# A graph layer on one core: statistics of 24 node groups computed in the edge stage, their bias added on VectorE

### What does this kernel compute?

```python
h = jnp.maximum(_layernorm(x), 0.0)
xn = layernorm(h, g1, b1)
msg = relu(xn[src] + edge_attr)
aggr = segment_sum(msg, dst, num_segments=50000)
t = (1.0 + eps_gin) * xn + aggr
t = relu(t @ Wg1 + bg1) @ Wg2 + bg2
h2 = h + t
f = gelu(layernorm(h2, g2, b2) @ Wf1 + bf1) @ Wf2 + bf2
out = x + h2 + f
```

### Which lines change?

For the first 24 groups the statistics of both norms are computed by VectorE and ScalarE in the edge stage, three groups behind each of eight edge steps, the last group first, so that the x rows of groups 5 to 0 stay in their buffers. SyncE issues the loads of x for it in threes, each three once a set number of scatter steps has landed (4, 5, 7, 9, 10, 12, 14 and 15). All their reciprocal roots are then taken at once by a square root on ScalarE and four operations on VectorE. In the node stage these groups have no statistics on VectorE and no power for the first two norms on GpSimd; groups 6 to 23 have their x loaded a second time. Their bias bg2 is not added by the matmul but by an addition to `h` on VectorE, behind `zT_lo`. `hT_hi` and `hT_lo` take over the memory of `same`.

```diff
+        READY = 24
+        READY_LOADS_AT = 4
+        READY_BEHIND = {15: 3, 16: 3, 17: 3, 18: 3, 19: 3, 20: 3, 21: 3, 22: 3}
...
-        hT_hi = sb("hT_hi", [P, SPLIT, ROWS], f32r)
-        hT_lo = sb("hT_lo", [P, SPLIT, ROWS], f32r)
+        hT_hi, hT_lo = same[0], same[1]
...
+        def is_ready(g):
+            return g.low < READY
+        def ready_turn(r):
+            return group(READY - 1 - r)
+        def ready_steps(period, stage):
+            r = 0
+            for t in range(-2, STEPS):
+                period(*(t + k if 0 <= t + k < STEPS else None for k in (2, 1, 0)))
+                for r in range(r, r + READY_BEHIND.get(t, 0)):
+                    stage(r)
+                r += t in READY_BEHIND
...
# SyncE
-            for q in range(XN):
-                load_x(group(q))
+            for r in range(READY):
+                if r >= XN:
+                    sp.wait_ge(r_raw1, r - XN + 1)
+                    sp.wait_ge(r_u, r - XN + 1)
+                if r % 3 == 0:
+                    sp.wait_ge(scattered, 16 * TILES * (READY_LOADS_AT + 5 * (r // 3) // 3))
+                g = ready_turn(r)
+                sp.dma_start(xn[g.slot(XN)][:, :, :], rows_of(x, g)).then_inc(x_in[g.slot(XN)], 16)
...
# GpSimd
-                if norm:
+                if norm and not is_ready(norm):
                     g = norm
-                    pool.wait_ge(n_var2, g.done())
+                    pool.wait_ge(n_var2, own(g))
...
# ScalarE, behind the edge steps
-            edge_turns(edge_period)
+            def ready_u(r):
+                g = ready_turn(r)
+                act.wait_ge(r_neg, r + 1)
+                if r >= 2:
+                    act.wait_ge(r_raw2, r - 1)
+                for j in range(TILES):
+                    last_u = nc.scalar.activation(u[g.slot(2)][:, j, :], xn[g.slot(XN)][:, j, :], ACT.Relu, bias=neg_all[:, g.low, j:j + 1])
+                last_u.then_inc(r_u, 1)
+            ready_steps(edge_period, ready_u)
+            act.wait_ge(r_var, READY)
+            nc.scalar.activation(root_all[:, :, :], var_all[:, :, :], ACT.Sqrt).then_inc(r_root, 1)
...
# VectorE, behind the edge steps: ready_stat(r) is bn_stats and bn_aggr of x, neg and var, each part
# followed by the same part of u of the group before (ready_u_stat, ready_u_aggr, ready_u_var)
-            edge_turns(edge_period)
+            def ready_stat(r):
+                g = ready_turn(r)
+                dve.wait_ge(x_in[g.slot(XN)], 16 * (r // XN + 1))
+                for j in range(TILES):
+                    last_raw = nc.vector.bn_stats(raw1[:, j, :], xn[g.slot(XN)][:, j, :])
+                last_raw.then_inc(r_raw1, 1)
+                if r >= 1:
+                    ready_u_stat(r - 1)
...
+            ready_steps(edge_period, ready_stat)
+            ready_u_stat(READY - 1)
+            ready_u_aggr(READY - 1)
+            ready_u_var(READY - 1)
...
# VectorE, node stage
-                if norm:
+                if norm and not is_ready(norm):
                     dve.wait_ge(n_u, norm.done())
                     for j in range(TILES):
                         last_raw = nc.vector.bn_stats(raw2[:, j, :], u[norm.slot(2)][:, j, :])
...
+                if gin and is_ready(gin):
+                    dve.wait_ge(n_h, gin.done())
+                    h_flat = h[gin.slot(2)][:, :, :].rearrange("p j f -> p (j f)")
+                    nc.vector.tensor_tensor(h_flat, h_flat, bg2_tiles[:, :], ALU.add).then_inc(n_hb, 1)
...
-                if mean:
+                if mean and not is_ready(mean):
...
# TensorE
-                    nc.tensor.matmul(ps_g[:, :], ones[:, :], bg2_parts[:, :], start=True, stop=False)
+                    if not is_ready(g):
+                        nc.tensor.matmul(ps_g[:, :], ones[:, :], bg2_parts[:, :], start=True, stop=False)
```

More of the change, by code:

```diff
@@ L118, in gnn_layer @@
         wf2_lo = sb("wf2_lo", [P, SPLIT, P], f32r)
+        bg2_tiles = sb("bg2_tiles", [P, ROWS])
         LEAD = 16
@@ L155, in gnn_layer @@
         XR, XN, TB = 4, 6, 4
+        READY = 24
+        READY_LOADS_AT = 4
+        READY_BEHIND = {15: 3, 16: 3, 17: 3, 18: 3, 19: 3, 20: 3, 21: 3, 22: 3}
+        assert READY % XN == 0 and sum(READY_BEHIND.values()) == READY and READY < GROUPS
+        var_all = sb("var_all", [P, READY, 2 * TILES])
+        root_all = sb("root_all", [P, READY, 2 * TILES])
+        guess_all = sb("guess_all", [P, READY, 2 * TILES])
+        r_all = sb("r_all", [P, READY, 2 * TILES])
+        neg_all = sb("neg_all", [P, READY, TILES])
+        mv2_all = sb("mv2_all", [P, READY, TILES, 2])
         xn = [sb(f"xn{k}", [P, TILES, P]) for k in range(XN)]
@@ L213, in gnn_layer @@
         scattered = sem("scattered")
+        r_raw1, r_mv1, r_neg, r_u, r_raw2, r_mv2, r_var, r_root, r_guess, r_half, r_off, r_done = (sem(f"r_{n}") for n in ("raw1", "mv1", "neg", "u", "raw2", "mv2", "var", "root", "guess", "half", "off", "done"))
+        n_hb = sem("n_hb")
         x_in, tab_in, stored = [sem(f"x_in_{k}") for k in range(XN)], [sem(f"tab_in_{k}") for k in range(TB)], sem2("stored")
@@ L235, in group, with own, x_count @@
             return Turn(q, 12, lap, low)
+        def is_ready(g):
+            return g.low < READY
+        def own(g, back=0):
+            return g.done(back=back) - READY
+        def x_count(g):
+            return g.done_in_slot(XN) + (0 if g.low < XN else 0) + 16 * (READY // XN - 1)
+        def ready_turn(r):
+            return group(READY - 1 - r)
         def parts_of(s):
@@ L511, in period @@
                     g = gin
-                    act.wait_ge(n_r12, g.done())
+                    if is_ready(g):
+                        act.wait_ge(r_done, 1)
+                    else:
+                        act.wait_ge(n_r12, own(g))
                     if g.low >= 2:
@@ L515, in period @@
                     for j in range(TILES):
-                        last_h = nc.scalar.activation(h[g.slot(2)][:, j, :], u[g.slot(2)][:, j, :], ACT.Relu, scale=r12[g.slot(2)][:, j:j + 1])
+                        last_h = nc.scalar.activation(h[g.slot(2)][:, j, :], u[g.slot(2)][:, j, :], ACT.Relu,
+                                                      scale=r_all[:, g.low, j:j + 1] if is_ready(g) else r12[g.slot(2)][:, j:j + 1])
                     last_h.then_inc(n_h, 1)
@@ L532, in period @@
                     g = mean
-                    act.wait_ge(n_neg1, g.done())
+                    if is_ready(g):
+                        if g.low == 0:
+                            act.wait_ge(r_raw2, READY)
+                        act.wait_ge(x_in[g.slot(XN)], x_count(g))
+                    else:
+                        act.wait_ge(n_neg1, own(g))
                     if g.low >= 2:
@@ L537, in period @@
                     for j in range(TILES):
-                        last_u = nc.scalar.activation(u[g.slot(2)][:, j, :], xn[g.slot(XN)][:, j, :], ACT.Relu, bias=neg1[g.slot(2)][:, j:j + 1])
+                        last_u = nc.scalar.activation(u[g.slot(2)][:, j, :], xn[g.slot(XN)][:, j, :], ACT.Relu,
+                                                      bias=neg_all[:, g.low, j:j + 1] if is_ready(g) else neg1[g.slot(2)][:, j:j + 1])
                     last_u.then_inc(n_u, 1)
@@ L692, in edge_period @@
                     last_w.then_inc(es_w, 1)
-            edge_turns(edge_period)
+            def ready_stat(r):
[6 more added lines that the diff above has]
+                    ready_u_stat(r - 1)
+                dve.wait_ge(r_raw1, r + 1)
+                nc.vector.nop(nofuse=True)
+                for j in range(TILES):
+                    last_mv = nc.vector.bn_aggr(mv1[:, j, :], raw1[:, j, :])
+                last_mv.then_inc(r_mv1, 1)
+                if r >= 1:
+                    ready_u_aggr(r - 1)
+                dve.wait_ge(r_mv1, r + 1)
+                nc.vector.tensor_scalar(neg_all[:, g.low, :], mv1[:, :, 0], -1.0, None, ALU.mult).then_inc(r_neg, 1)
+                nc.vector.tensor_scalar(var_all[:, g.low, 0:TILES], mv1[:, :, 1], LN_EPS, None, ALU.add)
+                if r >= 1:
+                    ready_u_var(r - 1)
@@ new lines, in ready_u_stat, with ready_u_aggr @@
+            def ready_u_stat(r):
+                g = ready_turn(r)
+                dve.wait_ge(r_u, r + 1)
+                for j in range(TILES):
+                    last_raw = nc.vector.bn_stats(raw2[:, j, :], u[g.slot(2)][:, j, :])
+                last_raw.then_inc(r_raw2, 1)
+            def ready_u_aggr(r):
+                g = ready_turn(r)
+                dve.wait_ge(r_raw2, r + 1)
+                nc.vector.nop(nofuse=True)
+                for j in range(TILES):
+                    last_mv = nc.vector.bn_aggr(mv2_all[:, g.low, j, :], raw2[:, j, :])
+                last_mv.then_inc(r_mv2, 1)
@@ new lines, in ready_u_var @@
+            def ready_u_var(r):
+                g = ready_turn(r)
+                dve.wait_ge(r_mv2, r + 1)
```

(66 more changed lines are left out.)

### Where does the old version spend its time?

The page is one execution under the profiler, slowest core; times in us unless marked ns, Lnnn a source line. Parts: engine busy times, 40 slices in busy tenths (PEclk is TensorE's granted clock), DMA queues, the critical chain, the costliest instruction groups (busy, mean ns, idle before and its releaser), DMA issues.

```text
span 1265.5 us, 23814 instructions
## 1 busy us (share of the span) xinstructions
PE 1077.8 (85%) x5766; PEld 865.7 (68%) x5766; DVE 1056.7 (84%) x5054; ACT 901.8 (71%) x1967; POOL 1083.5 (86%) x1095
## 2 busy tenths in 40 slices
PE   2887845344049999999999999999999999999998
PEld 2777744344037777777777777777777777777775
DVE  4999963436069999999999999999999999999992
ACT  2333321112039999999999999999999999999995
POOL 6767888886659999999999999999999999999995
PEclk8989887666569999999999999999999999999999
DMA  8996443333321222222222222223222223222310
GB/s 307 410 362 137 70 57 50 38 39 31 26 65 61 91 85 92 85 92 84 93 83 94 81 95 80 97 79 98 77 99 77 100 76 101 76 100 77 100 59 34
DMA packets 79309, 125.31 MB, mean 99 GB/s; under 512 B 16333, under 2 KB 30285, under 8 KB 79170
## 3 DMA queue, kind: packets, MB, share of 16 engines
q1 hardware_dynamic: 51776, 104.16, 23.6%
q0 software_dynamic: 17600, 13.12, 7.4%
q10 hardware_dynamic: 9794, 6.50, 1.8%
HBM read 65.29 MB, written 58.46 MB: 98 GB/s over the span
## 4 chain that ended last, share of the span: by engine, by line
PE 70%; POOL 12%; DMA 11%; issue 5%; DVE 1%; ACT 1%; POOLq 0%; SPq 0%; DVEq 0%; ACTq 0%
PE ps_h L904 21%; PE ps_y L919 13%; POOL aggregate_table L375 10%; PE ps_g L965 7%; DMA aggregate_table<-fill_rows 7%; PE ps_zy L886 7%; PE ps_y L914 4%; PE ps_y L916 4%; PE ps_y L915 4%; PE ps_x L886 3%; DMA aggregate_table<-sums,where_i 3%; PE ps_a L950 2%; PE ps_a L951 2%; PE ps_a L952 2%; PE ps_g L962 2%
## 5 line engine op out<-in xcount | busy, mean ns | idle before, releaser
L496 ACT ACTIVATE hT<-ps_h,bf_all 128x512 f32<-128x512 f32 x392 | 270.9, 692 | 1.9 <-PE ps_h L904 1.1
L391 POOL TENSOR_TENSOR hT_lo<-hT,hT_hi 128x512 fp32r<-128x512 f32 x196 | 245.6, 1273 | 3.3 <-ACT hT_hi L501 3.3
L421 POOL TENSOR_SCALAR xn<-x,neg,r 128x128 f32<-128x128 f32 x392 | 197.4, 517 | 20.4 <-POOL r L415 20.4
L408 POOL TENSOR_TENSOR r<-var,neg_half 128x8 f32<-128x8 f32 x98 | 162.1, 1654 | 52.8 <-DVE var L772 52.8
L375 POOL DMA_INDIRECT aggregate_table<-sums,where_i x100 | 160.2, 1602 | 53.5 <-issue 28.1
L919 PE MATMUL ps_y<-hT,wf 128*128 128x512 f32 x392 | 200.4, 593 | 1.3 <-ACT hT L496 1.3
L904 PE MATMUL ps_h<-xT_hi,wf_hi 128*128 128x512 f32 x392 | 170.7, 436 | 0.6 <-DVE xT_lo L755 0.6
L829 DVE SCALAR_TENSOR_TENSOR z<-w,r,tab 128x128 f32<-128x128 f32 x392 | 125.2, 377 | 42.7 <-DMA tab<-aggregate_table 42.0
L904 PE MATMUL ps_h<-xT_hi,wf_lo 128*128 128x512 f32 x392 | 155.3, 396 | 0.0
L904 PE MATMUL ps_h<-xT_lo,wf_hi 128*128 128x512 f32 x392 | 154.6, 394 | 0.0
L501 ACT ACTIVATE hT_hi<-ps_h,bf_all 128x512 fp32r<-128x512 f32 x196 | 134.4, 686 | 0.0
(11 more groups left out here) (125 smaller groups left out, 2715.5 us busy)
## 6 DMA issues: line engine op xcount, KB each, us to landing
aggregate_table<-fill_rows SPq DMA_DIRECT2D x25, 1024.0 KB, 13.0
xn<-x_dram SPq DMA_DIRECT2D x98, 256.0 KB, 3.0
tab<-aggregate_table SPq DMA_DIRECT2D x98, 256.0 KB, 2.8
out_dram<-y SPq DMA_DIRECT2D x98, 256.0 KB, 2.0
attr<-edge_attr_dram ACTq DMA_DIRECT2D x24, 256.0 KB, 3.6
aggregate_table<-sums,where_i POOLq DMA_INDIRECT x100
xs<-x_dram,src_i POOLq DMA_INDIRECT x64, 5.2
wf<-L_gnn_Wf_dram SPq DMA_DIRECT2D x2, 256.0 KB
```

What stands on the lines that cost most here:

```text
L391: nc.gpsimd.tensor_tensor(hT_lo[:, c, :], hT[:, c, :], hT_hi[:, c, :].bitcast(f32), ALU.subtract).then_inc(n_gelu_lo, 1)
L408: nc.gpsimd.tensor_tensor(r12[k][:, :], var12[k][:, :], neg_half[:, :], ALU.pow).then_inc(n_r12, 1)
L421: last_xn2 = nc.gpsimd.tensor_scalar(xn2[g.slot(2)][:, j, :], x2[g.slot(2)][:, j, :], neg3[:, j:j + 1], r3[:, j:j + 1], ALU.add, ALU.mult)
L496: nc.scalar.activation(hT[:, c, :], ps_h[c % 3][:, :], ACT.Gelu, bias=bf1_all[:, c:c + 1]).then_inc(n_gelu, 1)
```

### How fast was the old version?

| quantity | value |
|---|---|
| time, median of 3 runs (lowest, highest) | 1269.49 us (1267.67, 1269.56) |
| time of the profiled execution | 1267.24 us |
| span of the profiled execution | 1265.5 us, 23814 instructions |
| PE busy | 1077.8 us (85%), 5766 instructions |
| DVE busy | 1056.7 us (84%), 5054 instructions |
| ACT busy | 901.8 us (71%), 1967 instructions |
| POOL busy | 1083.5 us (86%), 1095 instructions |
| chain that ended last | PE 70%, POOL 12%, DMA 11%, issue 5% |

### Faster or slower?

Change in run time: -0.41%.

The changed kernel took 1262.54 us (median of 19 runs) against 1268.73 us for the kernel before on the same chips (19 runs). The ratio is 0.9959, with a 95% interval of 0.9951 to 0.9967: 4 to 6 us faster. The profiled execution took 1261.23 us, with a span of 1259.5 us against 1265.5.

A forecast was written before the change was run, and what follows sets the result against it. The prediction took TensorE to bound the node stage and summed 1269.5 - 5.5 (bias matmul) - 2.0 (first groups) + 0.7 (extra loads) = 1262.7 us. It gave 8 times in 10 between 1258.5 and 1267.5.

The forecast's parts named there:

- the two gains that the sum was made of: Node stage: 5.5 us from the bias matmul taken off TensorE in 24 groups, 2.0 us from the first two or three groups.
- TensorE sets the pace of the node stage: Node stage: TensorE busy for all 200.00 us of 200 us, while ScalarE, VectorE and GpSimd keep 5 to 8% idle.
- The matmul is worth 0.23 us, the distance of the starts, and not the 0.40 us of its record: Node stage, TensorE: starts 0.23 us apart, so removing the 512-column bias matmul saves 0.23 us a group.
- 24 x 0.23 = 5.5 us: Node stage: dropping the bias matmul in 24 groups saves 5.5 us, with ScalarE able to follow a period shorter by 2.5%.
- The first groups give back 2 us, as TensorE waits for VectorE there: Start of node stage: with statistics gone, about 1 us a group comes back in the first groups, 2 us in all.
- The extra loads beside the scatters cost 0.7 us: Edge stage: 0.7 us allowed for the extra loads that run beside the scatters.
- the whole edge term: Edge stage: the moved statistics fit into VectorE's waits, and extra loads add 0.7 us, a net loss.
- The statistics fit into VectorE's waits for gathered rows: Edge stage: three groups a step cost VectorE 9 us, which fit into waits of 12 us each.
- It could be slower by 16 us, by 2 us on each of eight steps: Edge stage, strongest opposing case: 24 loads hold up eight scatter steps and gathered rows by 2 us each, ending at 1278 us.

### Why the time came out as predicted, and the sum behind it did not

The forecast was 1262.7 us, and 1262.54 us were measured. The total was right; the two gains that the sum was made of were far too large, and two others stood in no term. The measured gain is 4 to 6 us. In the profiled pair it is 6.0 us and divides as follows, with the help of runs that made parts of the change alone:

- **Addresses in SBUF: about 2 us, the largest part.** The kernel before with the seven new tensors merely declared took 0.9983 of its time (0.9973 to 0.9992), and every group 9.033 us in place of 9.054.
- **The bias swap: 1.6 us.** With the matmul put back and all else kept, groups 2 to 22 took 9.033 us in place of 8.923, 0.110 us a group, 2.2 us over 20 groups and about 2.5 over all. At the start of the node stage the addition on VectorE cost 0.9 us of it again. The spans of the two profiled executions are 1261.1 and 1259.5 us; the ratios of the two kernels (0.9966 and 0.9959) overlap.
- **The first x loads moved away from the first scatters, less what the new work in the edge stage costs: 1.3 us.** The kernel before with these loads held back took 0.9982 of its time (0.9972 to 0.9991), and its node stage started 2.1 us earlier. The 1.3 us are of the pair; between the means of four traces with the old edge stage and three with the new one it is 1.9.
- **The statistics gone from the start of the node stage: 1.0 us.** With the statistics alone moved, the third group's `xT_hi` on ScalarE started 34.34 us behind the stage's first `z` on VectorE, in place of 35.30. This is one profiled execution against one.

Point by point:

*TensorE sets the pace of the node stage.* Right. With the statistics of 24 groups gone and the matmul kept, VectorE was idle for 50 us of 160, and the period didn't move (9.033 and 9.032 us with and without the statistics). The engine that was 95% busy was worth nothing to the period by itself.

*The matmul is worth 0.23 us, the distance of the starts, and not the 0.40 us of its record.* Right as the most that it can be worth. The Trainium skill (TensorE: Matmul & The Clock Gate, Back-to-back issue gap) gives N / 2.4 + 2.5 ns for an isolated warm matmul, about 216 ns for 512 columns, and about 131 ns each in a stream of weight loads and matmuls. The trace agrees with neither: it has 230 to 235 ns a matmul in this stream, and the measured number is the one to use.

*24 x 0.23 = 5.5 us.* This step failed: the term was about twice too large. Only 0.11 us a group came back, and behind the first groups. The forecast asked whether ScalarE, 7.6% idle, could follow a period shorter by 2.5%, and answered by its share of idle time. But ScalarE works in a fixed order, and the gelu whose result the down matmul needs ended 0.33 us ahead of it before. Once the bias matmul was gone, it ended 0.14 us ahead, too late for the weight load to go on ahead, and TensorE lost 0.11 to 0.12 us. With that gelu moved one place forward in ScalarE's order, the period fell from 8.923 to 8.865 us, and the next gelu became the wait. ScalarE's 7.6% of idle time did not show how little slack this one result had.

*The first groups give back 2 us, as TensorE waits for VectorE there.* Too large: from the first z (VectorE's first result from the table, with which the node stage starts) to the third group the profiled executions differ by 0.1 us. The first step was as forecast: `ps_a` of the second group started 2.4 us earlier, of which 1.3 are the earlier z. With the statistics alone moved, 1.0 us of the stretch was gained. What the forecast left out is that the other half of the change puts work into the same chain: VectorE's addition of the bias, 0.46 us of waiting for `h` and about 0.6 us of its own, stands ahead of the statistics of `x` that GpSimd needs for `xn`. In the second group TensorE waited 2.07 us for `xn`, and `ps_x` started 1.21 us later than in the kernel with the statistics alone moved, with z at the same time to 0.02 us. From z to the start of `xn` it took 13.84 us in the kernel before, 12.39 with the statistics alone moved, and 13.58 in the changed kernel. TensorE's granted clock from 370 to 380 us was low as well (0.66 of full speed against 0.74 before), and its matmuls of 512 columns stood 0.42 us apart, the spacing of 1.2 GHz, until 379 us, where the kernel before had 0.23 us from 375 us on. But it was just as low (0.63) in the execution that gained 1.0 us. Over all traces it was 0.63 to 0.66 with the statistics moved and 0.54 to 0.84 without; whether the change itself lowers it stays open.

*The extra loads beside the scatters cost 0.7 us.* The sign of the whole edge term was wrong: the node stage started 1.3 us earlier. The diff doesn't only add loads: it moves the six that had been issued at 99 us, in the middle of the first step's scatters. These had held up the second step's start: 3.89 us of waiting against 1.57. The forecast counted the added loads and missed the moved ones. The Trainium skill (DMA: Bandwidth & Descriptors, Issuing engines are not separate DMA queues) says that transfers started by different engines run on the same 16 DMA engines and interleave. Here the trace agrees: with SyncE's loads beside it, GpSimd's first scatter step took 13.6 to 15.2 us, without them 10.7 to 11.6. The 0.7 us for the added work itself may well be right. With the first loads held and nothing added, z started at 354.98 us; with the added loads and statistics too, at 355.37 to 355.75 us in three executions. These 0.4 to 0.8 us are no more than executions of one edge stage differ by, so the runs don't settle it.

*The statistics fit into VectorE's waits for gathered rows.* Right. VectorE's waits for gathered `xs` rows shrank from 60 us in the second half of the edge stage to 11 us, and the scatters ran on.

*It could be slower by 16 us, by 2 us on each of eight steps.* It wasn't. From the fifth to the last step the changed kernel took 206.04 us, and the kernel before with only its first loads held 205.86. The step from 10 to 11 took 11.59 us in the changed kernel, against 10.58 before, but 10.43 and 10.35 in two other executions with the same edge stage.

*In no term: placement.* The 74 groups that the change doesn't touch became 0.02 to 0.03 us shorter each. Putting two tiles into the memory of others brought nothing (0.9999, 0.9989 to 1.0008); declaring the new tensors, which shifts the tiles behind them, brought 0.021 us a group by itself.

So 5.5 + 2.0 - 0.7 = 6.8 us of forecast gain met, in the profiled pair, 2.6 us in groups 2 to 22, 0.1 us at the start, 1.3 us up to the first z and 1.9 us from group 22 on. Besides, the sum started from 1269.5 us, and the kernel before took 1268.73 when timed beside the changed one. The narrow hit is luck: it owes more to errors that cancelled than to the sum.

One more point: the bias swap pays only where the statistics have left VectorE. The bias moved to VectorE by itself made the kernel slower, 1.0044 (1.0027 to 1.0061), at 9.300 us a group, for VectorE had 0.35 us idle a group and the addition takes some 0.6.

### What carries over to other kernels?

- Before you count what work taken off a saturated engine is worth, look in one period for each result that it takes from another engine, and how long before its use that result ends. Here a gelu that ended 0.33 us ahead held a gain of 0.23 us down to 0.11, and the idle share didn't show it.
- When a diff delays or moves a transfer, read what ran beside it at its old place too. And compare more than one execution before you price what is left: a stretch of 204 to 206 us differed by 1.7 us between kernels with the same edge stage. A transfer that nobody waits for can hold up one that everybody waits for, and one wait can be a cheaper gain than the whole rework.
- If groups that a change doesn't touch change their period, declare the change's tensors alone, unused, and time that before you credit the change.

### What did the runs show of the hardware that was not expected?

Addresses in SBUF alone changed the period of a stage that TensorE fills: 9.054, 9.054, 9.049, 9.057 and 9.070 us a group where the six tensors for the statistics were not declared, and 9.026, 9.032, 9.032 and 9.033 where they were. In the kernel before and in the one with the tensors merely declared, the 22 steps from a 512-column matmul on float32r tiles to the next start took 5701 and 5680 ns a group in the mean of 56 groups, and all other steps together 3353 ns in both. So the whole difference lies behind these matmuls, where single steps became up to 7 ns shorter or 5 ns longer. In two kernels with the same addresses (the kernel before, and it with its first loads held) the 22 steps agree within 1 ns each. The Trainium skill (SBUF — State Buffer, SBUF: two separate sides) says that TensorE and ScalarE have ports of their own and wait on no one. These runs do not show a wait, but they do show a spacing that depends on addresses, and here the measurement decides. Which tile's address matters, and what it meets there, stays open.
